# Routed experts and a quantised FFN on one core: a merge, a cast and the statistics at other places in the slots

## The chip, the cores and the metric

One core of a Trainium2 chip (trn2) runs the kernel. The metric is the device time of one launch in microseconds: 323.32 us before, the median of three runs (322.91 to 324.89). The engines are named TensorE (PE in the profile), VectorE (DVE), ScalarE (ACT), GpSimd (POOL) and SyncE (SP, which only issues DMAs here).

## What is computed

x is (4, 512, 512) float32, so 2048 tokens of width D = 512. There are four experts, each a 512 x 512 matrix that serves as gate, up and down weight at once. A token's expert is its token id (13 to 99985) clipped to the vocabulary of 25000 and divided by 6250. Most tokens belong to the last expert. Then comes a gated FFN of inner width F = 2048 with quantised activations (8 bit, scale per token) and ternary weights (scale per matrix).

```python
h = layernorm(x)
e = min(clip(token_ids, 0, 24999) // 6250, 3)
x = x + (silu(h @ C[e].T) * (h @ C[e].T)) @ C[e].T     # for each token, its own expert's C
h = layernorm(x)
g = silu(bit_linear(h, w_gate)) * bit_linear(h, w_up)   # 2048 wide
g = ln_weight * g * rsqrt(mean(g * g) + 1e-6)
x = x + bit_linear(g, w_down)
```

bit_linear rounds its input to 127 / max|row| and its weight to -1, 0 or 1 by 1 / mean|w|.

## The kernel before, in words

**Sort and gather.** VectorE ranks the tokens by expert, and the rows of x are gathered into 16 sorted tiles of 128 tokens by indirect DMAs from GpSimd's queue. Three tiles can hold tokens of two experts. For those there are three extra tiles ("extra rows"), which run the same rows through the other expert. So the first half has NS = 19 **slots**: 0 to 2 are the extra ones (NX = 3), slot s above 2 is tile s - 3. The results of the extra slots are kept in y_extra and added to their tiles later by `merge(b, t)` (L1315), whose tile address is read from a register.

**Context.** Each expert's matrix is transposed on TensorE in 16 groups of four 128 x 128 blocks (`transpose_group`), and split into two float16 parts: ScalarE's `group_hi` (L666) writes the high part, VectorE's `group_lo` (L1262) the rest. Between them `keep_warm(n)` (L902) issues n matmuls of 128 x 512 whose result nobody reads.

**A slot.** Each engine has its own hand-written order, and semaphores tie them together. For slot s:
- slot_stats(s), VectorE: mean and variance of the rows (L1269, L1273, L1277). Then slot_r(s) on GpSimd: pow and bias (L479, L482). Then slot_xn(s) on ScalarE: the normalised rows (L682).
- slot_xt(s), TensorE: four transposes (L938). slot_xh(s) on ScalarE (L674) and slot_xl(s) on VectorE (L1283) split them into high and low float16 parts. slot_xt(s) needs slot_xl(s - 1), as both use one PSUM bank.
- slot_z(s), TensorE: 12 matmuls of 128 x 512 (L956); the last four need slot_xl(s). slot_z(3) also waits for all 16 low parts of the context. Then slot_silu(s) on ScalarE (L657) and slot_h(s) on VectorE (L1312).
- slot_ht(s), slot_hh(s), slot_hl(s): the same split for h (L949, L690, L1289). slot_y(s): 12 matmuls (L956); the last four need slot_hl(s). slot_add(s) on VectorE adds the result into the tile in X1 (L1298).

TensorE's order in the slot loop, for t from 4 to 18, is slot_ht(t - 1), slot_z(t), slot_xt(t + 2), slot_y(t - 1). VectorE's is slot_h(t), slot_xl(t + 2), [merge], slot_stats(t + 3), slot_add(t - 2), [tile steps], slot_hl(t). ScalarE's is slot_silu(t), slot_xh(t + 2), [weight_abs], slot_hh(t), slot_xn(t + 3).

**Beside the slots** the FFN's weights are made ternary. Each of 12 chunks of 128 x 2048 is loaded; ScalarE sums its absolute values (`weight_abs`, L790, in slots 2 to 13); TensorE adds up a matrix's four sums (`weight_total`, L928), VectorE makes the mean (slots 6, 10, 14); GpSimd rounds and clips (L588 and L594, one chunk a slot in slots 6 to 17), and SP transposes by DMA (`weights_T`, L399).

**Tiles.** The first FFN tiles start inside the last slots. For tile u: tile_stats, tile_mean and tile_var on VectorE (L1420, L1427, L1434, L1435); x_scalars on GpSimd (L528); tile_xc on ScalarE (L742: minus the mean, into the one buffer xc); tile_max, tile_inv and tile_factor on VectorE (L1443, L1447, L1453); x_steps on GpSimd (L536, L539); tile_xi on ScalarE (L749: int16 in the one buffer xi); tile_qx on VectorE (L1461: a cast to bfloat16); tile_qxT on SP (L408). From slot 16 on (`WITH_TILE`) gate_up(0, 0, c) (L1016) stands between the slot's matmuls. After slot 18 the tile loop has 48 matmuls of 128 x 512 for each tile.

Of the kernel before, what the change touches and what calls it, by code (L numbers as in the profile page):

```python
# [26 lines left out]
def routed_experts_then_quantised_ffn(  # L27
# [21 lines left out]
    NX = E - 1  # L49
    NS = NX + NT  # L50
# [12 lines left out]
    with ctx:  # L63
# [169 lines left out]
        ln_bn = sem("ln_bn")  # L233
# [4 lines left out]
        xn_ok = sem("xn_ok")  # L238
# [110 lines left out]
        MERGE = 7  # L349
# [282 lines left out]
        def _(act):  # L632
# [169 lines left out]
            for t in range(4, NS):  # L802
                slot_silu(t)
                if t + 2 < NS:
                    slot_xh(t + 2)
                u = t - FIRST - 1
                if u == 0:

                    act.wait_ge(w_q, 2 * WN - 1)
                if u in (0, 1):  # L810
                    tile_xc(u, u)
                weight_abs(t)
                if t == WITH_TILE:
                    act.wait_ge(w_q, 2 * WN)
                    act.wait_ge(b_gu, 1)
                if t >= WITH_TILE:
                    silu(0, 0, t - WITH_TILE)
                if t == WITH_TILE + 1:
                    tile_xc(2, 0)
                if t == WITH_TILE + 2:  # L820
                    square(0, 0, 0)
                slot_hh(t)
                if t + 3 < NS:
                    slot_xn(t + 3)
                if u in (0, 1):
                    tile_xi(u, u)

# [32 lines left out]
        def _(pe):  # L860
# [57 lines left out]
            spread_norms(0)  # L918
            keep_warm(6)
            transpose_group(6)  # L920
            keep_warm(10)

            def weight_total(w):

# [197 lines left out]
        def _(dve):  # L1122
# [192 lines left out]
            def merge(b, t):  # L1315


                if b == 0:
                    for i in range(NX, NS):
                        dve.wait_ge(x_in[i], 16)  # L1320
                else:
                    dve.wait_ge(merged, b)

                dve.wait_ge(ln_bn, t + 3)
                dve.wait_ge(xn_ok, t + 3)
                dve.wait_ge(added, t - 2)
                tau = tau_of[b]
                tile = X1[:, bass.ds(tau, D)]
                nc.vector.tensor_tensor(tile, tile, y_extra[b], ALU.add).then_inc(merged, 1)
                dve.wait_ge(merged, b + 1)  # L1330
# [68 lines left out]
            slot_xl(3)  # L1399
            group_lo(13)  # L1400
            group_lo(14)
            slot_stats(4)
            group_lo(15)
            slot_hl(2)
            slot_stats(5)

# [137 lines left out]
            def result(u, par):  # L1544
                dve.wait_ge(d_ok, u + 1)
                dve.wait_ge(p_d, u + 1)
                if past(u, RES):
# [2 lines left out]
                nc.vector.scalar_tensor_tensor(res[u % RES], d_ps[par], sh[:, par, 11:12], X1[:, u * D:(u + 1) * D],  # L1550
                                               ALU.mult, ALU.add).then_inc(res_ok, 1)

            for t in range(4, NS):
                u = t - FIRST
                if t == MERGE - 2:
                    tau_of = [dve.value_load(tau_i[0:1, b:b + 1], min_val=0, max_val=(NT - 1) * D) for b in range(NX)]
                slot_h(t)
                if u == 2:
                    tile_qx(0, 0)
                if t + 2 < NS:  # L1560
                    slot_xl(t + 2)
                if t == WITH_TILE + 1:
                    tile_mean(2, 0)
                if MERGE <= t < MERGE + NX:
                    merge(t - MERGE, t)
                if t + 3 < NS:
                    slot_stats(t + 3)
                slot_add(t - 2)
                if u - 1 in (0, 1):
                    tile_max(u - 1, u - 1)  # L1570
                    tile_inv(u - 1, u - 1)
                    tile_factor(u - 1, u - 1)
                if t - 1 in MEAN:

                    w = MEAN[t - 1]
                    dve.wait_ge(w_tot, w + 1)
                    link(nc.vector.tensor_reduce(col(wmean, w), wtot_ps[:, 0:WN], AXX, ALU.add))
                    link(nc.vector.tensor_scalar(col(wmean, w), col(wmean, w), 1.0 / (D * F), QUANT_EPS,
                                                 ALU.mult, ALU.max))
                    link(nc.vector.tensor_scalar(col(wq127, w), col(wmean, w), 1.0 / QMAX / ROOT_SCALE, None, ALU.mult))  # L1580
                    nc.vector.reciprocal(col(wscale, w), col(wmean, w)).then_inc(w_mean, 1)  # L1581
                if t >= WITH_TILE:
                    hidden(0, 0, t - WITH_TILE)
                if t == NS - 1:
                    hidden_max(0, 0, 0)
                    slot_add(NS - 2)
                if t == WITH_TILE:
                    tile_qx(1, 1)
                    dve.wait_ge(added, NX + 3)
                    tile_stats(2, 0)  # L1590
                if t == WITH_TILE + 1:
                    tile_var(2, 0)
                if t == WITH_TILE + 2:
                    tile_max(2, 0)
                    tile_inv(2, 0)
                    tile_factor(2, 0)
                slot_hl(t)
                if u in (0, 1):

                    dve.wait_ge(added, NX + u + 1)  # L1600
                if u in (0, 1):
                    tile_stats(u, u)
                    tile_mean(u, u)
                    tile_var(u, u)

            def step(u, par):

# [86 lines left out]
```

## Time and profile before

| what | value |
|---|---|
| median of 3 runs (lowest, highest) | 323.32 us (322.91, 324.89) |
| the profiled execution | 324.73 us |
| its span in the trace | 323.0 us |
| busy TensorE, VectorE | 303.4 us (94%), 247.0 us (76%) |
| busy ScalarE, GpSimd | 215.1 us (67%), 230.8 us (71%) |
| mean granted clock of TensorE | 0.991 of full speed |

Times in the trace are microseconds from the span's start. A row of the timeline gives start, length, engine, line, operation, output <- inputs, the form and the count; a bracket gives the engine's idle time just before it and what ended that. Lengths overlap a little, as instructions are pipelined: a matmul is shown 0.38 us long but follows the one before by much less. DVE, ACT and POOL are VectorE, ScalarE and GpSimd.

### The profile page before, as it was taken

What the parts mean: (1) busy time and instruction counts of PE and PEld (TensorE: products, weight loads), DVE (VectorE), ACT (ScalarE), POOL (GpSimd) and SP (SyncE); (2) the same over time, 40 slices, a digit from 0 to 9 for tenths busy, and PEclk for the clock granted to TensorE, in tenths of its full rate; (3) what the DMA queues carried; (4) which work ended last, traced back from release to release, by engine and by line L of the source; (5) the groups of instructions that cost most, each with busy time, mean ns of one, the idle gap of its engine ahead of it and who ended that gap; (6) DMA issues with size and microseconds to landing.
All of it is one profiled execution on the core that took longest, in us unless ns stands there. A gap on an engine that the chain in (4) does not pass through costs nothing.

```text
span 323.0 us, 5656 instructions
## 1 busy us (share of the span) xinstructions
PE 303.4 (94%) x1505; PEld 151.0 (47%) x1505; DVE 247.0 (76%) x565; ACT 215.1 (67%) x305; POOL 230.8 (71%) x298
## 2 busy tenths in 40 slices
PE   1799999999999998999999999999999999999993
PEld 1555645554555554544443444344444444444441
DVE  5798977657874689638868898989889898986591
ACT  3787578768666754345757877787777867787530
POOL 2354776247587676993479799997999979999554
PEclk9979999999999999999999999999999999999998
DMA  6989689206999396543223433534244433444303
GB/s 205 351 307 374 184 288 383 94 0 155 241 209 244 65 121 183 107 81 68 55 43 67 82 84 80 115 84 89 64 109 98 84 79 84 109 80 105 89 12 131
DMA packets 75615, 43.64 MB, mean 135 GB/s; under 512 B 66048, under 2 KB 66048, under 8 KB 75456
## 3 DMA queue, kind: packets, MB, share of 16 engines
q1 hardware_dynamic: 72784, 34.09, 44.4%
q0 software_dynamic: 2800, 9.18, 8.0%
q8 instruction: 14, 0.23, 0.3%
q14 instruction: 17, 0.14, 0.1%
HBM read 22.81 MB, written 4.19 MB: 84 GB/s over the span
## 4 chain that ended last, share of the span: by engine, by line
PE 35%; DVE 20%; issue 17%; ACT 13%; POOL 8%; DMA 4%; DVEq 1%; POOLq 0%; SPq 0%; ACTq 0%
PE psum L956 25%; ACT STAGE L774 6%; DVE STAGE L1471 5%; POOL STAGE L547 4%; DMA STAGE<-experts_dram 3%; DVE stb L1420 3%; ACT STAGE L757 2%; PE psum L1016 2%; PE psum L938 2%; PE psum L949 2%; DMA CT<-STAGE 2%; ACT w_junk L766 2%; DVE sx L1443 2%; POOL out_dram L574 2%; PE psum L905 1%
## 5 line engine op out<-in xcount | busy, mean ns | idle before, releaser
L1016 PE MATMUL psum<-WT,STAGE 128*128 128x512 bf16 x512 | 120.3, 379 | 0.1
L547 POOL TENSOR_TENSOR STAGE<-STAGE 128x512 f32<-128x512 f32 x64 | 81.4, 1273 | 22.8 <-DVE STAGE L1471 22.0
L1016 PEld LDWEIGHTS psum<-WT,STAGE 128*128 128x128 bf16 x512 | 49.8, 98 | 60.8 <-DMA STAGE<-STAGE 0.6
L1083 PE MATMUL psum<-WT,CT 128*128 128x512 bf16 x256 | 64.6, 379 | 1.4 <-DMA CT<-STAGE 1.4
L1471 DVE SCALAR_TENSOR_TENSOR STAGE<-psum,sx,STAGE 128x512 f32<-128x512 f32 x64 | 47.6, 747 | 9.4 <-ACT STAGE L757 8.4
L956 PE MATMUL psum<-CT,xT 128*128 x228 | 52.5, 379 | 0.9 <-DVE CT L1262 0.6
L956 PE MATMUL psum<-CT,hT 128*128 x228 | 52.3, 379 | 0.6 <-issue 0.6
L757 ACT ACTIVATE STAGE<-psum,sx 128x512 f32<-128x512 f32 x64 | 43.1, 676 | 9.9 <-PE psum L1016 7.1
L774 ACT ACTIVATE STAGE<-STAGE,sh 128x2048 int16<-128x2048 f32 x15 | 30.0, 2002 | 27.7 <-DVE sh L1535 27.7
L1083 PEld LDWEIGHTS psum<-WT,CT 128*128 128x128 bf16 x256 | 24.7, 98 | 32.3 <-DMA CT<-STAGE 3.0
L1478 DVE TENSOR_REDUCE sh<-STAGE 128x1 f32<-128x1024 f32 x31 | 37.4, 1206 | 1.8 <-POOL STAGE L547 1.8
L766 ACT ACTIVATE w_junk<-STAGE 128x1024 bf16<-128x1024 f32 x32 | 33.7, 1052 | 5.3 <-DVE STAGE L1471 4.6
L479 POOL TENSOR_TENSOR rx<-ve,half_neg 128x1 f32<-128x1 f32 x19 | 10.6, 559 | 32.5 <-DVE ve L1277 32.4
L956 PEld LDWEIGHTS psum<-CT,hT 128*128 128x128 f16 x228 | 22.3, 98 | 24.5 <-issue 1.4
L956 PEld LDWEIGHTS psum<-CT,xT 128*128 128x128 f16 x228 | 22.2, 98 | 24.4 <-issue 2.2
L1312 DVE SCALAR_TENSOR_TENSOR h_a<-psum,h_scale,g_a 128x512 f32<-128x512 f32 x16 | 12.0, 750 | 25.2 <-ACT g_a L657 23.6
L588 POOL TENSOR_SCALAR STAGE<-STAGE,wscale 128x2048 int32<-128x2048 f32 x12 | 23.8, 1980 | 1.9 <-DVE wscale L1581 1.9
L594 POOL TENSOR_SCALAR w_tern<-STAGE 128x2048 bf16<-128x2048 int32 x12 | 22.7, 1894 | 1.0
L690 ACT ACTIVATE hT<-psum 128x512 f16<-128x512 f32 x19 | 11.3, 597 | 18.0 <-PE psum L949 18.0
L790 ACT ACTIVATE w_junk<-STAGE 128x2048 bf16<-128x2048 f32 x12 | 22.9, 1907 | 0.0
L1542 DVE CAST STAGE<-STAGE 128x2048 bf16<-128x2048 int16 x15 | 10.5, 699 | 13.1 <-ACT STAGE L774 13.1
L657 ACT ACTIVATE g_a<-psum,z_scale 128x512 f32<-128x512 f32 x16 | 11.0, 686 | 14.1 <-PE psum L956 13.9
(164 smaller groups left out, 422.4 us busy)
## 6 DMA issues: line engine op xcount, KB each, us to landing
STAGE<-w_gate_dram SPq DMA_DIRECT2D x8, 512.0 KB, 9.0
STAGE<-w_up_dram SPq DMA_DIRECT2D x8, 512.0 KB, 7.3
STAGE<-w_down_dram SPq DMA_DIRECT2D x8, 512.0 KB, 5.1
STAGE<-experts_dram SPq DMA_DIRECT2D x3, 1024.0 KB, 8.5
STAGE<-experts_dram SPq DMA_DIRECT2D x2, 512.0 KB, 9.7
STAGE<-ln_weight_dram SPq DMA_DIRECT2D x1, 1024.0 KB, 6.0
X<-x_dram,idx POOLq DMA_INDIRECT x16, 6.5
STAGE<-STAGE SPq DMA_TRANSPOSE x16, 2.4
```

The source lines that it names most:

```text
L547: nc.gpsimd.tensor_tensor(hw[par][:, c * D:(c + 1) * D], h[:, c * D:(c + 1) * D], lnw[:, c * D:(c + 1) * D], ALU.mult).then_inc(hw_ok, 1)
L588: nc.gpsimd.tensor_scalar(w_chunk(c).bitcast(I32), w_chunk(c), col(wscale, c // WN), 0.0, ALU.mult, ALU.add).then_inc(w_int, 1)
L594: nc.gpsimd.tensor_scalar(w_tern[c % 2][:, :], w_chunk(c).bitcast(I32), 1.0, -1.0, ALU.min, ALU.max).then_inc(w_q, 1)
L757: nc.scalar.activation(g_b[n % RING], gate_ps[pair(n)], ACT.Silu, scale=sx[:, par, 6:7]).then_inc(gs_ok, 1)
L766: nc.scalar.activation(junk, h[:, half * F // 2:(half + 1) * F // 2], ACT.Square, scale=float(F) ** -0.5 / ROOT_SCALE, accum_out=sh[:, par ...
L774: nc.scalar.activation(qi, hw[par], ACT.Copy, scale=sh[:, par, 12:13]).then_inc(qi_ok, 1)
L790: nc.scalar.activation(w_junk[:, :], w_chunk(c), ACT.Abs, accum_out=col(wsum, c)).then_inc(w_abs, 1)
L956: done_by = nc.tensor.matmul(ps, rows[:, part * KC + k, :], CT[:, bass.ds(off + (cpart * KC + k) * D, D)], start=(part == 0 and cpart == 0 ...
L1016: done_by = nc.tensor.matmul(ps[pair(n)].rearrange("p (c i) -> p c i", i=P), qxT[par][:, k, :], block_w[:, k, :, :], start=(k == 0), stop= ...
L1083: done_by = nc.tensor.matmul(d_ps[par].rearrange("p (c i) -> p c i", i=P), qT[par][:, k, :], rows_w[:, k, :, :], start=(k == 0), stop=(k = ...
L1471: nc.vector.scalar_tensor_tensor(h[:, c * D:(c + 1) * D], up_ps[pair(n)], sx[:, par, 7:8], g_b[n % RING], ALU.mult, ALU.mult).then_inc(hb_ ...
L1478: nc.vector.tensor_reduce(sh[:, par, 5 + half:6 + half], hw[par][:, half * F // 2:(half + 1) * F // 2], AXX, ALU.max, apply_absolute_value ...
```

## The change

- TensorE's last `keep_warm(10)` ahead of slot_xt(0) becomes `keep_warm(7)`.
- On VectorE, group_lo(15) goes in front of slot_stats(4).
- The three merges (t = 7, 8, 9) go from before slot_stats(t + 3) to the end of the slot, behind slot_hl(t). Their waits are raised by one slot: for the statistics and normalised rows up to t + 3, and for slot_add(t - 2).
- tile_qx(0, 0) goes from slot 15, behind slot_h(15), to the end of slot 14.
- slot_stats(18) goes in slot 15 directly behind slot_h(15), in front of slot_xl(17).
- The statistics of tile 1 (now in `tile_first(1)`) go from the end of slot 14 to slot 15, between slot_stats(18) and slot_xl(17). Those of tile 0 stay at the end of slot 13.
- On ScalarE, tile_xc(1, 1) goes in slot 15 from behind slot_xh(17) to behind slot_xn(18), directly in front of tile_xi(1, 1).

```diff
@@ scalar, slot loop
                 if u == 0:
 
                     act.wait_ge(w_q, 2 * WN - 1)
-                if u in (0, 1):
-                    tile_xc(u, u)
+                if u == 0:
+                    tile_xc(0, 0)
                 weight_abs(t)
...
                 slot_hh(t)
                 if t + 3 < NS:
                     slot_xn(t + 3)
+                if u == 1:
+                    tile_xc(1, 1)
                 if u in (0, 1):
                     tile_xi(u, u)
@@ tensor
             keep_warm(6)
             transpose_group(6)
-            keep_warm(10)
+            keep_warm(7)
@@ vector, merge
-                dve.wait_ge(ln_bn, t + 3)
-                dve.wait_ge(xn_ok, t + 3)
-                dve.wait_ge(added, t - 2)
+                dve.wait_ge(ln_bn, t + 4)
+                dve.wait_ge(xn_ok, t + 4)
+                dve.wait_ge(added, t - 1)
@@ vector, before the slot loop
             group_lo(14)
+            group_lo(15)
             slot_stats(4)
-            group_lo(15)
             slot_hl(2)
@@ vector, slot loop
+            def tile_first(u):
+
+                dve.wait_ge(added, NX + u + 1)
+                tile_stats(u, u)
+                tile_mean(u, u)
+                tile_var(u, u)
+
...
                 slot_h(t)
                 if u == 2:
-                    tile_qx(0, 0)
+                    slot_stats(NS - 1)
+                    tile_first(1)
                 if t + 2 < NS:
                     slot_xl(t + 2)
                 if t == WITH_TILE + 1:
                     tile_mean(2, 0)
-                if MERGE <= t < MERGE + NX:
-                    merge(t - MERGE, t)
-                if t + 3 < NS:
+                if t + 3 < NS and u != 2:
                     slot_stats(t + 3)
                 slot_add(t - 2)
...
                 slot_hl(t)
-                if u in (0, 1):
-
-                    dve.wait_ge(added, NX + u + 1)
-                if u in (0, 1):
-                    tile_stats(u, u)
-                    tile_mean(u, u)
-                    tile_var(u, u)
+                if MERGE <= t < MERGE + NX:
+                    merge(t - MERGE, t)
+                if u == 0:
+                    tile_first(0)
+                if u == 1:
+                    tile_qx(0, 0)
```

On VectorE u is t - 13, on ScalarE it is t - 14.

## Rows read from the trace of the kernel before

**Rows 1.** Busy time by stretch: the tile loop. Columns: stretch, length, engines, granted clock, DMA, GB/s.
```profile
157.00:313.00 156.00, 154.03 (x715) 69.40 (x714) 129.26 (x268) 113.63 (x161) 132.17 (x174) 1.00 0.38 83
```

**Rows 2.** Who waited for whom, TensorE, up to 190 us.
```profile
PE psum L938 <- ACT xn L682: 1.3, 2, 1.0
```

**Rows 3.** Timeline, slot 3, three engines.
```profile
43.27 0.74 DVE L1262 SCALAR_TENSOR_TENSOR CT<-psum,scales,CT 128x512 f16<-128x512 f32 x1
...
44.25 2.76 PE L956 MATMUL psum<-CT,xT 128*128 x12 [0.56 <-DVE CT L1262]
...
47.05 0.69 ACT L657 ACTIVATE g_a<-psum,z_scale 128x512 f32<-128x512 f32 x1
...
48.44 0.68 DVE L1283 TENSOR_TENSOR xT<-psum,xT 128x512 f16<-128x512 f32 x1
...
49.88 0.60 PE L938 MATMUL psum<-ident,xn 128*128 128x128 f32 x4
```

**Rows 4.** Timeline, an ordinary slot (t = 12) and the next slot_h.
```profile
104.61 0.75 DVE L1312 SCALAR_TENSOR_TENSOR h_a<-psum,h_scale,g_a 128x512 f32<-128x512 f32 x1 [1.99 <-ACT g_a L657]
...
107.92 1.98 POOL L588 TENSOR_SCALAR STAGE<-STAGE,wscale 128x2048 int32<-128x2048 f32 x1
...
107.99 0.81 ACT L682 ACTIVATE xn<-X,nmr,rx 128x512 f32<-128x512 f32 x1
...
110.66 0.75 DVE L1312 SCALAR_TENSOR_TENSOR h_a<-psum,h_scale,g_a 128x512 f32<-128x512 f32 x1 [1.99 <-ACT g_a L657]
```

**Rows 5.** Timeline, TensorE: z(8) and z(11).
```profile
75.10 2.75 PE L956 MATMUL psum<-CT,xT 128*128 x12
...
95.04 2.75 PE L956 MATMUL psum<-CT,xT 128*128 x12
```

**Rows 6.** Timeline, TensorE: the start.
```profile
15.46 0.49 PE L914 MATMUL psum<-WT,ones_f 128*128 128x128 f32 x2 [1.97 <-DVE WT L1179]
...
18.41 3.12 PE L905 MATMUL psum<-WT 128*128 128x512 f16 x10
...
30.99 0.66 PE L938 MATMUL psum<-ident,xn 128*128 128x128 f32 x4 [0.22 <-ACT xn L682]
```

**Rows 7.** Busy time by stretch, columns as rows 1: inside the keep_warm matmuls.
```profile
17.00:19.50 2.50, 2.50 (x9) 1.48 (x8) 2.36 (x9) 2.29 (x5) 0.76 (x2) 0.50 0.69 176
```

**Rows 8.** Timeline, ScalarE: xn(0) and silu(0).
```profile
19.62 0.81 ACT L682 ACTIVATE xn<-WT,nmr,rx 128x512 f32<-128x512 f32 x1 [0.33 <-POOL nmr L482]
...
25.53 0.69 ACT L657 ACTIVATE g_a<-psum,scales 128x512 f32<-128x512 f32 x1 [0.48 <-PE psum L956]
```

**Rows 9.** Timeline, VectorE: group_lo(7).
```profile
27.32 0.75 DVE L1262 SCALAR_TENSOR_TENSOR CT<-psum,scales,CT 128x512 f16<-128x512 f32 x1 [0.32 <-ACT CT L666]
```

**Rows 10.** By source line: the merges (L1329) and the tile casts (L1461).
```profile
L1329 DVE TENSOR_TENSOR X<-X,WT x3: 693/1468/1516, 74.0 to 86.4; 128x512 f32 x3
...
L1461 DVE CAST STAGE<-STAGE x16: 259/260/1978, 123.8 to 290.1; 128x512 bf16<-128x512 int16 x16
```

**Rows 11.** Timeline, slots 14 to 16, three engines.
```profile
121.63 1.98 POOL L588 TENSOR_SCALAR STAGE<-STAGE,wscale 128x2048 int32<-128x2048 f32 x1 [1.06 <-DVE wscale L1581]
...
123.70 1.90 POOL L594 TENSOR_SCALAR w_tern<-STAGE 128x2048 bf16<-128x2048 int32 x1
123.76 1.98 DVE L1461 CAST STAGE<-STAGE 128x512 bf16<-128x512 int16 x1
...
125.45 2.75 PE L956 MATMUL psum<-CT,xT 128*128 x12
...
129.24 0.65 PE L938 MATMUL psum<-ident,xn 128*128 128x128 f32 x4 [1.04 <-ACT xn L682]
...
131.70 1.90 POOL L594 TENSOR_SCALAR w_tern<-STAGE 128x2048 bf16<-128x2048 int32 x1
...
133.12 0.63 DVE L1461 CAST STAGE<-STAGE 128x512 bf16<-128x512 int16 x1
```

**Rows 12.** Timeline, TensorE: a wait in the first tiles.
```profile
175.33 1.04 PE L1083 MATMUL psum<-WT,CT 128*128 128x512 bf16 x4 [0.58 <-DMA CT<-STAGE]
```

## The prediction

> **What bounds the kernel now.** I read the profile in this order: busy time by stage, the waits of TensorE, then the timelines of the four compute engines wherever TensorE had a gap. In the tile loop TensorE is busy 154.03 of 156 us with 715 recorded matmuls, 0.215 us each [rows 1]. In the slot loop it is busy as well, apart from waits that can be counted one by one. The list of waits has 1.3 us for a normalised slot, in two waits of which the longer has 1.0 [rows 2]; in the timeline stands one of 0.56 for a low part of the context [rows 3]. So an edit is worth what it takes from a gap of TensorE, and every other engine matters only through its deadline there. An ordinary slot lasts 6.05 us, from one slot_h on VectorE to the next (104.61, 110.66) [rows 4]; the three slots 8 to 10, from z(8) to z(11), take 95.04 - 75.10 = 19.94 us [rows 5] where three ordinary ones make 18.15 and the two 4-column matmuls of a weight total in the third I count at 0.14. The excess of 1.65 us, spread over the three, is the third gap.
>
> About what a measurement of this kernel can tell from no change is 1%, 3.2 us.
>
> **Part A, keep_warm(10) to keep_warm(7).** Three matmuls go, just ahead of slot_xt(0). The ten begin at 18.41 [rows 6]. TensorE's granted clock was 0.50 (the 1.2 GHz level) from 17.0 to 19.5 [rows 7], after 1.97 us idle up to 15.46 [rows 6]. Ten at that level (twice 0.215 each) would take 4.3 us and the ten took 3.12, so the last ones, the three that go among them, are of the 0.215 us kind: 0.65 us. xn(0), which slot_xt(0) needs, ends at 19.62 + 0.81 = 20.43 [rows 8]; the ten end about 21.36, the seven about 20.71, so xn(0) is no limit. How much of the 0.65 lives on? ScalarE waited 0.48 us for z(0) before its first silu at 25.53 [rows 8]; that idle time is all it can gain, plus the roughly 0.1 by which its instructions overlap. Behind it VectorE waited 0.32 us for a high part and began group_lo(7) at 27.32 [rows 9]; it moves with ScalarE, and with it slot_stats(2), xl(1) and xn(2), for which slot_xt(2) waited until 30.99 [rows 6]. From there everything follows this chain. I take 0.55 us; bounds are 0.2 (if VectorE, nearly full here, holds h(0)) and 0.65.
>
> The Trainium skill's page "TensorE: Matmul & The Clock Gate", section "What's actually happening", says that the number of matmuls at the slow clock changes from run to run of one kernel. This trace has one run and can't show it. By that page's sentence the three removed matmuls could be slow ones, and A would be worth up to twice as much before xn(0) caps it.
>
> **Part B, group_lo(15) before slot_stats(4).** z(3) waits for all sixteen low parts and began at 44.25 after a 0.56 us gap [rows 3]. group_lo(15) began at 43.27 [rows 3], behind the statistics of slot 4. Put ahead of them it ends a microsecond earlier, before TensorE gets to z(3), so z(3) begins about 0.7 us earlier (the gap and the slow restart after it). But slot_stats(4) is now 0.67 to 0.74 us later (the length of one low part, with or without its overlap). It feeds the pow and the bias on GpSimd and xn(4) on ScalarE; in ScalarE's order then come a weight sum and silu(3) at 47.05, without a pause; then h(3) and xl(4) on VectorE, 48.44 + 0.68 = 49.12 [rows 3]. slot_xt(5) needs xl(4), and ran at 49.88: there are 0.76 us of slack, and the move uses 0.67 to 0.74 of them. So xl(4) is ready at about 49.8 to 49.9, and slot_xt(5) runs when it ran before; the gap of 0.7 us is only moved from z(3) to slot_xt(5). I take 0.0 us gained, with bounds of 0.7 gained (if another wait than this chain lets silu(3) go) and 0.2 lost (restart of TensorE after the new gap). slot_hl(2) and slot_stats(5) stand behind both instructions and don't move. GpSimd's gathers 12 and 13 follow slot_r(4) and are 0.7 later; their slots come 40 us later.
>
> **Part C, the merges.** The three merges (slots 7, 8, 9) took 0.69, 1.47 and 1.52 us on VectorE [rows 10]. They stood ahead of slot_stats(t + 3), and so put off xn(t + 3), which slot_xt(t + 3) needs. Now each comes last in its slot. There it waits for xn(t + 3). In an ordinary slot that begins at 104.61, xn ends at 107.99 + 0.81 = 108.80, that is 4.19 us in; slot_hl is done by then too. GpSimd is then in its weight instruction L588, which ends at 107.92 + 1.98 = 109.90, 5.29 us in [rows 4]. Does the merge have to wait for it? The cast of tile 0 (L1461) took 1.98 us, from 123.76 to 125.74, while GpSimd's L594 ran from 123.70 to 125.60; the one of tile 1 began at 133.12 and ended at 133.75, while an L594 ran to 131.70 + 1.90 = 133.60 [rows 11]. Both ended 0.15 us after the GpSimd instruction: VectorE was kept out until it was over. The two long merges look the same. So I let the merge wait until 5.29 and run 0.55 to 0.69 us: it ends 5.84 to 5.98 us in, just before the next slot_h at 6.05. Then the cost is nothing and 1.65 us are gained. If it ends 0.1 late, slot_h has over a microsecond of slack to its transposes on TensorE, so nothing follows. Behind the merge on VectorE stands only slot_h(t + 1); GpSimd's next instruction, L594, may begin 0.6 later; its idle time in the slot (6.05 less 1.98, less 1.90, less two short ones) takes that. Bounds: 1.2 and 1.65.
>
> The Trainium skill, "SBUF — State Buffer", section "SBUF: two separate sides", has the pair of ports that VectorE and GpSimd share as a lock held for a whole instruction, taken by whichever starts first. The trace agrees (0.15 us after the end, twice). The page doesn't say who gets it between two GpSimd instructions that follow each other at once; my second rival is about that.
>
> **Part D, slots 14 to 16.** Now: z(16) begins at 125.45, its twelve matmuls take 12 x 0.215 = 2.59 us, and slot_xt(18) could run at 128.05; it ran at 129.24, after xn(18) [rows 11]. That is 1.2 us. The cause is in slot 15 on VectorE: the cast held it until 125.74, then xl(17), and only then the statistics of slot 18. The cast goes to the end of slot 14, where xi(0) is ready (ScalarE writes it in slot 14 already). It would be issued at about 122.05, just after slot_hl(14), while GpSimd runs L588 from 121.63 to 123.61 [rows 11]; by part C it ends at 123.75. slot_h(15), which now directly preceded the cast and ended at 123.85, then ends at 124.5, and its transposes run 0.44 ahead of z(16), at 125.01: in time. The statistics of slot 18 come directly after it. From slot_h to the end of xn an ordinary slot needs 4.19 us, 0.6 of it for an xl that is no longer between: 123.75 + 4.19 - 0.6 = 127.3, or 127.6 since GpSimd is free only at 125.60 [rows 11]. That is before 128.05. xl(17), now behind the statistics of slot 18 and of tile 1, some 2.1 us of work from 124.4, ends at about 127.1; slot_xt(18) needs that too: in time by 0.9. The removed work of slots 13 and 14 (tile_first) only changes place.
>
> What is late next? tile_xc(1) is now behind xn(18) on ScalarE, so about 127.6 to 128.3. VectorE's tile_max(1), the reciprocal and the factor wait for it, and queued behind them are slot_hl(15) and slot_h(16): slot_hl(15) ends at about 129.9, and y(15) needs it for its last third at 128.05 + 0.45 + 1.73 + 1.73 = 131.95. tile_xi(1) and then silu(16) run at about 130.1 to 130.8, h(16) ends at 131.5, and its transposes come after y(15), at 132.85. All in time. SP's transpose of tile 0 is issued 2 us earlier, and GpSimd's quantisation of slots 15 to 17 some 1.6 us earlier, so nothing is late for gate_up. Gain 1.2 us, with 0.05 for the restart; bounds 0.3 and 1.25.
>
> **Sum.** A 0.55, B 0.0, C 1.65, D 1.25: 3.45 us. From the tile loop on, TensorE is busy to 99% [rows 1], and the other engines of that loop take their start from it, so I let all of it reach the end. The profiled execution took 324.73 us (span 323.0): it would take 321.3. The median of the runs is 1.41 below the profiled execution; the same sum taken from it is 323.32 - 3.45 = 319.9 us.
>
> **Rivals.**
> 1. More than forecast: B's gap is gone for good (0.6 more). For it: the slack of 0.76 us against 0.67 to 0.74 is within what I can read. Against: then slot_xt(5) would have to run 0.7 earlier, and xl(4) can't. Or A is worth 1.2 because slow matmuls go. 319.2 us.
> 2. The other side: VectorE doesn't get in between L588 and L594, which follow each other within 0.1 us [rows 11]. L594 would then run from 5.37 to 7.27, and a merge end 7.27 + 0.55 = 7.8 us into its slot, and make slot_h(t + 1) 1.8 late; the old merge made the statistics 1.5 late and cost 0.55. Here the statistics are 1.8 late (0.85) and slot_h also misses its transposes (0.4): 1.25 each, 3.75 in place of 1.65. In slot 15 the cast ends at 125.74, slot_h(15) at 126.4, and its transposes wait 1.45 us in place of the 1.25 saved. Net: -0.55 + 2.1 + 0.2 = 1.75 slower, 325.1 us. Against: the cast at 133.12 ended although the next L588 was waiting; for: that cast is only 0.26 us long by itself [rows 10]. It decides as soon as the merge has to let L594 go first.
> 3. D only moves its gap: the chain xn(18), xc(1), max, factor, slot_hl(15), or silu(16), is longer than I read, or xl(17) late. D keeps 0.3: 320.9 us.
> 4. A is lost: VectorE is nearly full in the first slots, and what TensorE wins it waits out at slot_ht(0) and z(2). 320.4 us.
> 5. It doesn't do what it should: merges late by a little and the time given back in the first tiles, where the tile loop's own chain through quantisation and transposes sets the pace (TensorE waited 0.58 us for a transposed tile at 175.33 [rows 12]). Only about 0.8 us is left, 322.5 us.
>
> **Numbers.** Forecast 0.47 (own range 319.3 to 320.5; some six in ten of it over the 1% mark at 320.1); rival 1 0.16; rival 2 0.06; rival 3 0.11; rival 4 0.12; rival 5 0.08. Over 1% faster: 0.47 x 0.6 + 0.16 + a little of rival 4 = 0.47. Slower by over 1% (326.6) is beyond rival 2 and would take more than it: 0.03. Within 1%: 0.50. Range 318.6 to 322.4: it holds the forecast, rivals 1, 3, 4 and half of 5.
>
> **What would show it.** Right: z to z is 6.05 us in slots 8 and 9; each merge begins about 4.3 us into its slot and ends right behind an L588; no gap at z(3) but one of about 0.6 before slot_xt(5); slot_xt(18) directly behind z(16); the cast of tile 0 ends 0.15 us after an L588; the ht(0) and xt(2) of the start 0.2 and 0.55 earlier. Wrong: a merge that ends behind an L594; slots of more than 6.1 us; a new gap in slots 15 to 18 (at slot_ht(15) or y(15)); a granted clock below 1.00 once it has risen; or a tile loop in which TensorE waits over 1 us more than now.

## The result, and the profile after

The changed kernel takes 322.06 us (median of 10 runs, 321.89 to 322.50). The kernel before, measured in turn with it on the same chip, takes 324.11 us (10 runs, 322.91 to 324.89). The ratio is 0.994 with an interval of 0.993 to 0.996: 2.05 us are gained, where 3.45 were forecast. The profiled execution took 322.07 us, with a span of 320.3 us.

Busy time by stretch, the changed kernel: three stretches at the start, and a stretch of the tile loop of the same length as [rows 1], moved by the 3.32 us by which the loop begins earlier (columns as there).

```profile
14.50:17.00 2.50, 1.91 (x11) 1.24 (x12) 1.96 (x14) 1.66 (x1) 1.89 (x3) 1.00 0.49 128
17.00:19.50 2.50, 1.82 (x10) 0.72 (x8) 2.28 (x7) 2.21 (x6) 1.14 (x4) 1.00 0.68 152
19.50:22.00 2.50, 1.42 (x11) 1.17 (x11) 2.43 (x9) 2.33 (x4) 1.17 (x2) 1.00 0.98 356
...
153.68:309.68 156.00, 153.57 (x708) 68.64 (x707) 128.76 (x267) 112.90 (x160) 132.13 (x174) 1.00 0.39 83
```

In this execution the granted clock is 1.00 throughout the start; in that of [rows 7] it was 0.50. And in the tile loop TensorE is busy 0.46 us less than in [rows 1], with seven fewer recorded matmuls in the stretch.

Timeline, TensorE, the changed kernel (answers to [rows 3], [rows 5], [rows 6] and [rows 11]).

```profile
17.14 1.67 PE L907 MATMUL psum<-WT 128*128 128x512 f16 x7
20.23 0.65 PE L940 MATMUL psum<-ident,xn 128*128 128x128 f32 x4 [1.41 <-ACT xn L682]
...
42.70 2.75 PE L958 MATMUL psum<-CT,xT 128*128 x12
...
49.04 0.63 PE L940 MATMUL psum<-ident,xn 128*128 128x128 f32 x4 [0.33 <-DVE xT L1285]
...
74.55 2.75 PE L958 MATMUL psum<-CT,xT 128*128 x12
...
92.98 2.75 PE L958 MATMUL psum<-CT,xT 128*128 x12
...
123.39 2.75 PE L958 MATMUL psum<-CT,xT 128*128 x12
125.98 0.60 PE L940 MATMUL psum<-ident,xn 128*128 128x128 f32 x4
```

From top to bottom: the seven keep_warm matmuls end long before xn(0), and slot_xt(0) waits 1.41 us for it. z(3) has no gap, slot_xt(5) has one of 0.33. From z(8) to z(11) pass 18.43 us instead of 19.94. slot_xt(18), at 125.98, stands directly behind z(16).

The starts of six instructions of TensorE in both profiles show where the time was won and where it was lost again (us):

| | z(3) | z(8) | z(11) | z(16) | first down matmul | span's end |
|---|---|---|---|---|---|---|
| before | 44.25 | 75.10 | 95.04 | 125.45 | 163.95 | 323.0 |
| after | 42.70 | 74.55 | 92.98 | 123.39 | 160.63 | 320.3 |
| earlier by | 1.55 | 0.55 | 2.06 | 2.06 | 3.32 | 2.7 |

At the end of the slots (the first down matmul) 3.32 us are won, 0.13 short of the forecast sum. About 0.6 of this is the low clock at the start of the profiled execution of before: the kernel with part B alone, profiled at the full clock, has its first down matmul at 163.30. By the end of the kernel 0.65 is gone. The profiled execution of before itself stands 0.6 above its own median of these runs (324.73 and 324.11). These two differences, 0.65 and 0.6, with the 0.13, make up the error, and each had to be explained.

Timeline, VectorE and GpSimd, the changed kernel: the first merge.

```profile
75.34 1.98 POOL L588 TENSOR_SCALAR STAGE<-STAGE,wscale 128x2048 int32<-128x2048 f32 x1
...
76.55 1.30 DVE L1331 TENSOR_TENSOR X<-X,WT 128x512 f32 x1 [0.48 <-ACT xn L682]
77.40 2.20 POOL L594 TENSOR_SCALAR w_tern<-STAGE 128x2048 bf16<-128x2048 int32 x1
78.12 0.75 DVE L1314 SCALAR_TENSOR_TENSOR h_a<-psum,h_scale,g_a 128x512 f32<-128x512 f32 x1 [0.27 <-ACT g_a L657]
```

L588 ends at 77.32, the merge at 77.85, so it got in between L588 and L594, and L594 lasts 2.20 us instead of the usual 1.90. The other two merges show the same (1.33 us each, 0.53 after L588). slot_h(8) waits for silu and not for the merge.

Timeline, VectorE and GpSimd, the changed kernel: the cast of tile 0 and what follows it.

```profile
119.58 1.98 POOL L588 TENSOR_SCALAR STAGE<-STAGE,wscale 128x2048 int32<-128x2048 f32 x1 [1.06 <-DVE wscale L1589]
...
119.99 1.71 DVE L1463 CAST STAGE<-STAGE 128x512 bf16<-128x512 int16 x1
...
121.62 0.73 DVE L1314 SCALAR_TENSOR_TENSOR h_a<-psum,h_scale,g_a 128x512 f32<-128x512 f32 x1
...
124.34 0.68 DVE L1285 TENSOR_TENSOR xT<-psum,xT 128x512 f16<-128x512 f32 x1
```

The cast ends at 121.70, 0.14 after L588. To compare with the times of the prediction, 2.06 us are added (z(16) to z(16)): the cast ends at 123.76 (forecast 123.75), slot_h(15) at 124.41 (124.5), xl(17) at 127.08 (127.1).

### The profile page after: what moved, and what is told of

Same layout as the page of the kernel before. It is cut to its first block, busy times and chain, and to the rows that moved or that the text cites. A ratio compares the mean times of both kernels' runs of the same rounds, so it can differ in the third digit from the quotient of the medians.

```text
span 320.3 us, 5653 instructions
## 1 busy us (share of the span) xinstructions
PE 301.0 (94%) x1502; PEld 150.9 (47%) x1502; DVE 247.3 (77%) x565; ACT 214.6 (67%) x305; POOL 231.7 (72%) x298
## 4 chain that ended last, share of the span: by engine, by line
PE 49%; DVE 15%; issue 14%; POOL 7%; ACT 7%; DMA 5%; DVEq 0%; POOLq 0%; SPq 0%; ACTq 0%
PE psum L958 29%; PE psum L1018 9%; ACT STAGE L774 5%; DVE STAGE L1473 4%; POOL STAGE L547 4%; PE psum L1085 4%; PE psum L940 2%; PE psum L951 2%; PE psum L891 2%; DMA STAGE<-experts_dram 2%; DMA CT<-STAGE 2%; DVE stb L1422 2%; ACT STAGE L757 2%; POOL out_dram L574 2%; DVE sx L1445 2%
## 5 line engine op out<-in xcount | busy, mean ns | idle before, releaser
L588 POOL TENSOR_SCALAR STAGE<-STAGE,wscale 128x2048 int32<-128x2048 f32 x12 | 23.7, 1978 | 1.9 <-DVE wscale L1589 1.9
L594 POOL TENSOR_SCALAR w_tern<-STAGE 128x2048 bf16<-128x2048 int32 x12 | 23.7, 1971 | 1.1
```

What stands on the lines that cost most here:

```text
L588: nc.gpsimd.tensor_scalar(w_chunk(c).bitcast(I32), w_chunk(c), col(wscale, c // WN), 0.0, ALU.mult, ALU.add).then_inc(w_int, 1)
L594: nc.gpsimd.tensor_scalar(w_tern[c % 2][:, :], w_chunk(c).bitcast(I32), 1.0, -1.0, ALU.min, ALU.max).then_inc(w_q, 1)
```

## Experiments

All kernels compute the reference's function; only the shifted ones at the end add matmuls, whose result is overwritten. Times are medians with the number of runs; each ratio is to the kernel before in the same turn (its medians were 323.8 to 324.1).

**The parts alone.** Each is the kernel before with one part of the change: keep_warm(7); group_lo(15) in front of slot_stats(4); the merges at the end of their slots; the edits of slots 13 to 15.

> Only keep_warm(10) becomes keep_warm(7). Theory 1 (A is worth something only in an execution whose clock falls during these matmuls; at the full clock xn(0) is what slot_xt(0) waits for, and the removed matmuls were hidden): median 0.0 to 0.3 us faster than before, and in the profile TensorE idle just ahead of slot_xt(0) if the clock stayed at 1.00. Rival (A is worth its 0.55 us in every execution): 0.5 to 0.6 us faster.

> Only group_lo(15) goes in front of slot_stats(4). Theory 1 (the gap at z(3) only moves to slot_xt(5), by way of xn(4), silu(3), xl(4)): 0 us, between 0.1 faster and 0.2 slower; in the profile no gap at z(3), and slot_xt(5) idle for 0.3 to 0.7 us. Rival (the gap is gone): 0.6 us faster.

> Only the merges go to the end of their slots. Theory 1 (what the traces show up to the tile loop, 1.5 us, reaches the end): 1.5 us faster. Rival (the first tiles or the last one give part of it back, because the tile loop waits for something that does not move with TensorE): 0.8 to 1.2 us faster, while the first matmul of down begins 1.5 us earlier than before.

> Only the edits of slots 13 to 15 (cast of tile 0, statistics of slot 18 and tile 1, tile_xc(1)). Theory 1 (1.2 us up to the tile loop, all of it reaches the end): 1.2 us faster. Rival (part is given back in the tile loop): 0.5 to 0.9 us faster, while the first matmul of down begins 1.2 us earlier.

| part | us (runs) | ratio (95%) | forecast gain | measured |
|---|---|---|---|---|
| A | 324.10 (12) | 1.000 (0.999 to 1.001) | 0.55 | none |
| B | 324.2 (12) | 1.001 (0.999 to 1.002) | 0.0 | none |
| C | 323.05 (12) | 0.997 (0.995 to 0.998) | 1.65 | 1.0 to 1.1 |
| D | 322.74 (12) | 0.997 (0.995 to 0.998) | 1.25 | 1.1 to 1.3 |

A and B come to nothing. The trace of C has its first down matmul at 161.78, where A and B alone have 163.34 and 163.30, so it is 1.5 us ahead at the end of the slots; yet only 1.0 to 1.1 is left in its time. D (162.02, so 1.3 ahead) keeps nearly all.

Timeline, TensorE, with B alone, so with ten keep_warm matmuls.

```profile
17.32 2.32 PE L905 MATMUL psum<-WT 128*128 128x512 f16 x10
20.29 0.66 PE L938 MATMUL psum<-ident,xn 128*128 128x128 f32 x4 [0.64 <-ACT xn L682]
...
42.75 2.75 PE L956 MATMUL psum<-CT,xT 128*128 x12
...
49.08 0.63 PE L938 MATMUL psum<-ident,xn 128*128 128x128 f32 x4 [0.26 <-DVE xT L1283]
```

With the full clock even ten matmuls end before xn(0) (at 19.64), and slot_xt(0) runs at 20.29, where it runs with seven (20.23, after). The last two lines are part B as forecast: z(3) at 42.75, and the gap now in front of slot_xt(5).

Busy time by stretch, with A alone, whose profiled execution had the low clock again, as [rows 7] has it.

```profile
17.00:19.50 2.50, 2.50 (x9) 1.47 (x8) 2.36 (x9) 2.28 (x5) 0.77 (x2) 0.50 0.72 190
```

Here the seven ended at 20.87 and z(3) stood at 43.69, against 44.25 in [rows 3]: in such an execution A is worth its 0.55. Of the kernel before, 101 runs in the turns of these experiments were recorded with their mean granted clock. In 12 it was 0.992 or less, with a median of 324.7 us; in the other 89 the median was 323.9. The profile that I worked from (0.991) is of the first kind. The mean alone doesn't say where the clock was low; the traces do. Of the 18 here, the three with a mean of 0.992 or less (before, A alone, after_same_abs2) have 0.50 in these matmuls, and the others, with 0.995 or more, don't. With seven matmuls such an execution loses nothing that can be seen: A's three at 0.992 took 324.15 to 324.22 us, against its median of 324.10.

**Where does the tile loop lose 0.65 us?** My first reading: it waits for no single thing. Quantisation, its transpose and the next tile make a chain of period 10.08 us, while TensorE's work per tile is longer (48 matmuls of 0.215 us are 10.3), so that now and then a longer period (a slip) stands among those of 10.08. From one transpose of a quantised hidden tile (L418, the input of down) to the next in SyncE's queue pass, before, 10.18, 10.08, 10.07, 10.08, 11.23, 10.07, 10.08, 10.07 and 11.23 us; after, 10.19, 10.07, 10.28, 10.09, 10.07, 11.25, 11.43, 10.08 and 10.07. The long ones fall where a small VectorE instruction meets GpSimd's multiply.

Timeline, VectorE and GpSimd, before.

```profile
218.03 0.26 DVE L1461 CAST STAGE<-STAGE 128x512 bf16<-128x512 int16 x1
218.14 1.27 POOL L547 TENSOR_TENSOR STAGE<-STAGE 128x512 f32<-128x512 f32 x1
218.20 1.22 DVE L1523 TENSOR_TENSOR sh<-sh 128x1 f32<-128x1 f32 x1
```

An instruction of 0.16 us on one column took 1.22 and ended with GpSimd's multiply. My second theory was that C's start time adds such slips. The first three kernels below take them out (tile_qx in front of hidden_max, and the max as a form that isn't kept out: in before_port it took 0.21 us at 218.30, inside a multiply that ran from 218.08 to 219.34); the fourth takes away the new gap of 0.33 at slot_xt(5).

```diff
-                nc.vector.tensor_tensor(s[:, 7:8], s[:, 5:6], s[:, 6:7], ALU.max).then_inc(v_m, 1)
+                nc.vector.tensor_scalar(s[:, 7:8], s[:, 5:6], s[:, 6:7], None, ALU.max).then_inc(v_m, 1)
@@ step
+                if live(u + 1) and past(u, 2):
+                    tile_qx(u + 1, 1 - par)
                 if live(u - 1) and past(u, 2) and not last(u - 1):
                     hidden_max(u - 1, 1 - par, 1)
-                if live(u + 1) and past(u, 2):
-                    tile_qx(u + 1, 1 - par)
```

> The kernel before, with two steps of the tile loop kept clear of GpSimd's multiplications: tile_qx stands ahead of hidden_max instead of behind it, and the maximum of two columns is a tensor_scalar with one tensor input and a column as the scalar. Theory 2 (in the tile loop VectorE's cast or tensor_tensor comes now and then just after a GpSimd multiplication has begun and is kept out for up to 1.25 us; how often depends on the phase in which the loop starts, and that is what changes the pass-through of a gain): no interval between two tile_qi is above 10.6 us after the third, and 0 to 0.6 us faster than before. Rival (the slips of 1.15 us are waits for TensorE, which the loop needs anyway): intervals of 11.2 us stay and the time is the same.

> The same with the merges at the end of their slots. Theory 2: the 1.5 us that the merges give up to the tile loop now reach the end: 1.4 to 1.6 us faster than before_port. Rival (the loss is in the transfers, whose landing times are not touched by this): 1.0 us faster than before_port, as c_alone against before.

> The changed kernel with the same two steps kept clear. Theory 2: 0.4 to 0.8 us faster than the changed kernel, so 2.4 to 2.9 us faster than before. Rival: 2.0 us, as the changed kernel.

> The changed kernel with ScalarE's first weight sum ahead of slot_hh(2) instead of behind slot_xn(4), in time in which ScalarE was idle. Theory (the gap that group_lo(15) removed came back at slot_xt(5) by way of xn(4), the weight sum, silu(3), h(3), xl(4)): no gap at slot_xt(5), z(4) starts 0.5 to 0.7 us earlier in the profile than with the changed kernel, and the end 0.3 to 0.7 earlier. Rival (something else holds slot_xt(5), such as xn(5) behind GpSimd's gathers): z(4) less than 0.2 earlier.

Timeline, SyncE's queue, the kernel before with these two edits: the transposes of the quantised hidden tiles.

```profile
242.52 1.78 SPq L418 DMA_TRANSPOSE CT<-STAGE  x1
...
252.92 1.98 SPq L418 DMA_TRANSPOSE CT<-STAGE  x1
...
263.29 1.82 SPq L418 DMA_TRANSPOSE CT<-STAGE  x1
```

The slips are gone: the intervals are 10.40 and 10.37, and 10.37 to 10.43 for the whole loop. But the kernel takes 324.58 us (ratio 1.002, 1.001 to 1.003), 0.6 more. So I read 10.4 us per tile as TensorE's own pace, 10.08 as a chain that runs ahead of it, and a slip as the way in which it waits for TensorE. That taking the slips out brings time is refuted in any case. C with these edits takes 323.83 (0.9995, 0.9985 to 1.0006), the changed kernel with them 322.73 (0.996, 0.995 to 0.998), 0.8 and 0.7 more than without them.

In the fourth kernel the gap at slot_xt(5) is gone, but it brings nothing: 322.01 us (6 runs, 0.995, 0.993 to 0.996). z(4) is 0.2 us earlier than in the changed kernel (0.46 counted from slot_xt(0), 20.48 here and 20.23 there), but a new gap follows, and y(3) runs at 53.22 in both. Timeline, TensorE, that kernel.

```profile
48.81 0.66 PE L940 MATMUL psum<-ident,xn 128*128 128x128 f32 x4
...
49.84 2.76 PE L958 MATMUL psum<-CT,xT 128*128 x12
...
53.22 2.76 PE L958 MATMUL psum<-CT,hT 128*128 x12 [0.19 <-issue]
```

**Theory 3: the wait behind the merge.** The merge is followed by a wait for its own result, which goes to VectorE's next instruction. Before, that was the first one of slot_stats. Now it is slot_h, which has three waits already (silu, the transposes, the scales). With a fourth, each of the three slots gets one semaphore instruction more in VectorE's compiled program (396 in the traces of these kernels, 393 in those of the others). All kernels with these three (so far C alone, after, c_port, after_port, after_abs2) have one thing in common, which no kernel without them has. Timeline, VectorE, C alone, and below it the changed kernel.

```profile
232.22 0.16 DVE L1447 RECIPROCAL sx<-sx 128x1 f32<-128x1 f32 x1
232.75 0.75 DVE L1471 SCALAR_TENSOR_TENSOR STAGE<-psum,sx,STAGE 128x512 f32<-128x512 f32 x1 [0.36 <-issue]
```

```profile
230.92 0.16 DVE L1449 RECIPROCAL sx<-sx 128x1 f32<-128x1 f32 x1
231.45 0.75 DVE L1473 SCALAR_TENSOR_TENSOR STAGE<-psum,sx,STAGE 128x512 f32<-128x512 f32 x1 [0.37 <-issue]
```

VectorE stands still for 0.36 to 0.37 us and waits for nothing that the profile shows. In c_same and after_same the wait is moved to the next slot_stats, so that the program has no more semaphore instructions than before. before_pad is the opposite test: the kernel before, with a wait that is long met added to slot_h in the same three slots.

```diff
@@ merge
                 nc.vector.tensor_tensor(tile, tile, y_extra[b], ALU.add).then_inc(merged, 1)
-                dve.wait_ge(merged, b + 1)
@@ vector, slot loop
+                if MERGE < t <= MERGE + NX:
+                    dve.wait_ge(merged, t - MERGE)
                 if t + 3 < NS and u != 2:
                     slot_stats(t + 3)
```

> The merges at the end of their slots, with their last wait (for the merge itself) moved from behind the merge to the next slot_stats. Behind the merge it made a fourth wait of slot_h(t + 1), which the program holds as three more semaphore instructions of VectorE than before; in front of slot_stats it needs none. Theory 3 (the tile loop gives back 0.5 us of the merges' gain because VectorE's later instructions stand three places further in its code, and a late instruction then falls where the loop has no slack): 1.4 to 1.6 us faster than before, no idle time by 'issue' at VectorE's hidden products near 197 and 232 us. Rival (what is given back depends on when the loop starts, not on the code): 1.0 us, as c_alone.

> The kernel before with one more wait, on a semaphore long satisfied, ahead of slot_h in slots 8, 9 and 10: three more semaphore instructions of VectorE and nothing else. Theory 3: 0.3 to 0.6 us slower than before, and idle time of 0.3 to 0.4 us by 'issue' at VectorE's hidden products near 198 and 234 us. Rival: no change (0 to 0.1 us).

> The changed kernel with the merges' last wait moved in the same way. Theory 3: 0.3 to 0.6 us faster than the changed kernel, so 2.4 to 2.7 us faster than before. Rival: 2.0 us, as the changed kernel.

> The same, with ScalarE's first weight sum ahead of slot_hh(2) as in after_abs2. That run moved z(4) by only 0.2 us, so I expect 0.0 to 0.2 us beyond after_same; with a rival that the two together start the loop in a phase in which more is lost (0.2 slower than after_same).

Timeline, VectorE, c_same, the same two instructions.

```profile
231.79 0.17 DVE L1446 RECIPROCAL sx<-sx 128x1 f32<-128x1 f32 x1
231.97 0.75 DVE L1470 SCALAR_TENSOR_TENSOR STAGE<-psum,sx,STAGE 128x512 f32<-128x512 f32 x1
```

The stop is gone. c_same takes 322.40 us (5 runs, 0.995, 0.994 to 0.996), 1.54 less than before, all that C wins in the slots. after_same takes 321.19 (4 runs, 0.9915, 0.990 to 0.993): 2.75 less than before and 0.9 less than the changed kernel, faster than both kernels. From the first down matmul to the end of the span pass 159.05 us before, 158.9 in c_same, 158.96 in after_same, but 159.67 after and 159.8 in C alone. after_same_abs2, which takes away the gap at slot_xt(5) as well, has 321.17 us: no more.

The traces also show where TensorE loses the time. Timeline, the changed kernel.

```profile
236.37 1.25 POOL L547 TENSOR_TENSOR STAGE<-STAGE 128x512 f32<-128x512 f32 x1
236.52 1.25 DVE L1463 CAST STAGE<-STAGE 128x512 bf16<-128x512 int16 x1
...
245.75 0.55 PEld L1085 LDWEIGHTS psum<-WT,CT 128*128 128x128 bf16 x4 [0.62 <-DMA CT<-STAGE]
...
301.35 1.90 PE L1018 MATMUL psum<-WT,STAGE 128*128 128x512 bf16 x8 [0.17 <-DVE STAGE L1473]
...
309.31 1.86 PE L1097 MATMUL psum<-ident,STAGE 128*128 128x128 f32 x15 [0.70 <-DVE STAGE L1508]
```

Behind the stop (231.45) the next cast meets GpSimd's multiply and takes 1.25 us for 0.26. So two long periods (11.25, 11.43) stand side by side, the transpose of the hidden tile begins at 241.09 (239.36 in after_same), and TensorE waits for it. From one matmul's start to the next pass 0.51 us at 245.75, 0.55 at 301.35 and 1.08 at 309.31; in after_same the same steps take 0.215, 0.33 and 0.87. That is 0.73 us, the difference of the two loops (0.71). C alone and before_pad have the two long periods and the step of 0.51 to 0.52 as well (247.07, 248.28).

**Why the stop is where it is.** Counting VectorE's instructions in the trace, semaphore instructions among them, the stop is at the 704th in all six kernels that have it (the five, and before_pad below): 0.45 us from the start of the instruction before, where the same pair usually takes 0.10. They pause at the 448th and the 576th too, 256 and 128 places earlier, for 0.42 us instead of 0.07. The other twelve kernels have it as well, at the 576th: 0.46 instead of 0.10. At their 704th place stands a semaphore instruction behind a reduction of 1.21 us, and its step is the 0.45 of other tiles. So the stop isn't made by the three waits; they move the program by three places, and another instruction stands where VectorE pauses. Why it pauses there, the runs don't show.

before_pad shows the other direction only half. Timeline, VectorE, before_pad.

```profile
233.44 0.16 DVE L1447 RECIPROCAL sx<-sx 128x1 f32<-128x1 f32 x1
233.97 0.75 DVE L1471 SCALAR_TENSOR_TENSOR STAGE<-psum,sx,STAGE 128x512 f32<-128x512 f32 x1 [0.37 <-issue]
```

The stop is there, the periods are those of after (10.28, 11.27, 11.42), and from the first down matmul to the end pass 159.63 us. The profiled execution (324.55) is one of the slower group, and its span is 322.8 where A and B alone have 322.3. But the median is 323.98, as before (1.000, 0.9986 to 1.0015), because its runs fall in two groups: six from 323.17 to 323.56 and six from 324.40 to 325.44. So three waits more cost about 0.5 us in that execution; that they make this kernel slower on the median is not shown.

**Theory 4: does a start that is 1 us later cost 1 us at the end?** Two groups 1.2 us apart suggest that the tile loop has two courses. The kernel before has them too: of its 101 runs 11 lie from 322.64 to 323.36, none between that and 323.64, the rest above. These are after_same with 2, 4, 8 or 12 matmuls repeated ahead of z(11), which shift the rest by 0.43, 0.86, 1.72 and 2.58 us.

> after_same with two matmuls of slot 11 done once more (0.43 us of TensorE). Theory 4 (a pure shift of the slots reaches the end unchanged): 321.19 + 0.43 = 321.6 us. Rival (the tile loop gives back or adds up to 1.2 us by its phase): off that by more than 0.3 us, or two groups of times about 1.2 us apart.

> The same with four matmuls (0.86 us). Theory 4: 322.05 us. Rival: off that by more than 0.3 us, or two groups.

> The same with eight matmuls (1.72 us). Theory 4: 322.9 us. Rival: off that by more than 0.3 us, or two groups.

> The same with twelve matmuls (2.59 us), which is about where the kernel before starts its tile loop. Theory 4: 323.8 us. Rival: off that by more than 0.3 us, or two groups.

| shift | us (runs) | lowest to highest | above after_same |
|---|---|---|---|
| 0.43 | 321.78 (5) | 321.77 to 321.93 | 0.59 |
| 0.86 | 322.30 (6) | 322.04 to 322.39 | 1.1 |
| 1.72 | 323.21 (10) | 323.00 to 324.43 | 2.0 |
| 2.58 | 324.97 (10) | 323.74 to 325.44 | 3.8 |

Small shifts arrive at the end: the first three medians are 0.2 to 0.3 above their size, and in the profiles the loops last 158.97, 158.96 and 159.03 us, as in after_same. So a gain in the slots is not swallowed by the loop. But three of the ten runs of the third lie at 323.9 to 324.4, and the largest costs 1.2 to 1.7 us more than its size in six of ten. Timeline, TensorE, shift12, and below it after_same.

```profile
176.01 1.04 PE L1088 MATMUL psum<-WT,CT 128*128 128x512 bf16 x4 [1.82 <-DMA CT<-STAGE]
```

```profile
171.91 1.04 PE L1085 MATMUL psum<-WT,CT 128*128 128x512 bf16 x4 [0.59 <-DMA CT<-STAGE]
```

The wait of [rows 12] became 1.82 us: one transposed tile came 1.2 later than its shift explains. What came with it is in the traces. DMA queues and issues: shift12 from 170.0 to 176.5 us, below it after_same from 167.5 to 173.0 (the same tile), then before from 201.0 to 207.0.

```profile
q8 instruction: 1, 0.02, 0.9%
...
CT<-STAGE SPq DMA_TRANSPOSE x1, 5.5
```

```profile
q8 instruction: 1, 0.02, 1.4%
...
CT<-STAGE SPq DMA_TRANSPOSE x1, 4.3
```

```profile
q8 instruction: 1, 0.02, 1.0%
...
CT<-STAGE SPq DMA_TRANSPOSE x1, 6.0
```

The queues that the profile calls instruction move 8 or 16 KB at a time; by their name these are parts of the program. A line gives transfers, MB and share; the last number of the other line is the time from issue to landing in us. In shift12 such a transfer of 16 KB starts 2.7 us behind the transpose, while the tile is on its way; in after_same it starts only behind the landing. The 18 traces have 270 of these transposes. For 186 no instruction transfer starts on the way, and all of them land after 4.24 to 4.31 us. For 84 one does, and 60 of these land later, after up to 5.96 us. TensorE waits only for some: 0.79 us at 207.37 in before and likewise in after_same (203.91), but neither in shift12 nor with D alone, where the transfer came 2.9 us earlier in the tile. Timeline, TensorE, before, and below it D alone at the same tile.

```profile
207.37 1.04 PE L1083 MATMUL psum<-WT,CT 128*128 128x512 bf16 x4 [0.79 <-DMA CT<-STAGE]
```

```profile
204.52 1.03 PE L1085 MATMUL psum<-WT,CT 128*128 128x512 bf16 x4
```

D's profiled execution took 321.94 us, one of its two fastest, and its loop 158.1 us, 0.97 less than before. So one difference between the courses is which tile an instruction transfer meets. No run moved the transfers alone, so this is read from the traces and not tested.

## Why the prediction was wrong, point by point

- **What bounds the kernel.** Right. TensorE's gaps in the slots went as read, and 3.32 of the 3.45 us were won by the end of the slots, in the two profiled executions. At the full clock in both it is about 2.7 (163.30 to 160.63).
- **Part A: the failed step is "TensorE's granted clock was 0.50 ... the three that go among them, are of the 0.215 us kind: 0.65 us".** The arithmetic was right for that execution, and A is 0.55 there. But by the mean clock of the runs the slow stretch belongs to about one execution in eight of the kernel before. Otherwise the ten end before xn(0), which the same text called "no limit", and A measured 0.0 in place of 0.55. Rival 4 had A lost, but for another reason (VectorE full): in the changed kernel TensorE waits 1.41 us for xn(0) already ahead of slot_xt(0). The Trainium skill's page "TensorE: Matmul & The Clock Gate" ("What's actually happening") has the number of slow matmuls change from run to run; the runs agree (12 of 101 by their mean clock). I drew from it only that A could be worth more; it also could be nothing, and that end was missing from the bounds of 0.2 to 0.65.
- **Part B.** Right: the gap was moved from z(3) (0.56) to slot_xt(5) (0.33, where about 0.6 was named), and the measured gain is 0. Removing the moved gap too brings nothing (after_abs2, after_same_abs2), so rival 1 was wrong about its worth as well.
- **Part C.** Right in the slots: 1.51 us from z(8) to z(11) for 1.65, and the merge got in between L588 and L594, so rival 2 fell. Mis-sized in the end: with its wait behind it the merge leaves 1.0 to 1.1 us, without it 1.54.
- **Part D.** Right: slot_xt(18) directly behind z(16), the chain within 0.4 us of the times given, 1.1 to 1.3 us measured for 1.25. Rival 3 fell.
- **The sum: the failed step is "so I let all of it reach the end".** The other engines of the loop did not just start earlier. Three more semaphore instructions on VectorE came with C, the loop took 0.65 us longer, and moving one wait gave that back (c_same, after_same): they put VectorE's pause in front of a product of the tile loop. The prediction asked what the merge itself would wait for, but not to which instruction the wait behind it would be tied. Rival 5 had the loop right and its chain through quantisation and transposes, but named the first tiles and a time given back there; the loss stands at 245.75, 301.35 and 309.31, and a later start alone (shift2, shift4) makes none. That the stop goes with the place in the program is shown. That it costs 0.65 us whatever else happens is not: before_pad has the same stop and on the median no loss.
- **The base.** The forecast was taken from the median of three runs, 323.32; in the ten runs measured with the changed kernel it was 324.11. Two of the three (322.91, 323.32) were of the rarer, faster group: luck of a small sample. From that, 3.45 would have given 320.7; 2.05 was the gain. A 0.55 and the loop 0.65 cover 1.2 of the 1.4 missing. The measured 322.06 lies in the stated range of 318.6 to 322.4, near its end; what failed are the two terms above.

## What to carry to other kernels

A gap that one profile shows behind a low granted clock may be in few of the executions: before an edit is priced on it, look whether the profiled execution stands above the median, and work the step out at the full clock too. When an instruction moves, ask to which instruction its trailing wait is now tied, and whether the program gets longer by it: here an idle wait elsewhere in the program moved a pause of 0.35 us onto an instruction that mattered, and placing the wait where few stand already was worth 0.9 of 2.75 us. A gain made ahead of a steady loop reaches the end, but check from a mark at the loop's start to the end whether the loop kept its length.

## What I had not expected of the hardware

- VectorE gets in between two GpSimd instructions that follow each other at once: the merge of 1.30 us ended 0.53 after L588, with L594 started 0.08 after L588's end. L594 then took 2.20 us instead of 1.90, three times out of three.
- A two-input VectorE instruction on 128x1 is kept out by GpSimd like a long one: 1.22 us for one of 0.16. As a tensor_scalar with a column as its operand it took 0.21 inside the same multiply (before_port).
- Taking such slips out made the kernel 0.6 us slower (before_port). A slip is not by itself a loss; only two side by side were seen to cost TensorE time (0.30 us at 245.75, after).
- VectorE pauses for about 0.35 us at fixed places of its program, whatever stands there: at the 576th instruction in all 18 traces, in six of them visibly also at the 448th and 704th. Three semaphore instructions more decide whether the pause at the 704th falls in front of a product (idle 0.36 to 0.37 us); without them a semaphore instruction behind a reduction stands there, and no pause shows.
- A DMA transpose of a hidden tile lands after 4.24 to 4.31 us when no transfer of the program's instructions starts on its way, and after up to 5.96 when one does; none was late without one (270 in 18 traces).
- The tile loop has courses about 1.2 us apart for the same program (before_pad, shift12, and 11 of 101 runs of the kernel before).
